# Three split passes in place of fp32 for one spread of a four-layer graph network

**Profile.** How to read it: one execution, slowest core, us unless ns; L and a number is a source line. 1 busy time by engine, 2 the same in 40 slices (tenths; PEclk the granted TensorE clock), 3 DMA queues, 4 the chain that set the end, 5 groups by cost and what they waited for, 6 DMA issues and landing times.

```text
span 176.0 us, 4161 instructions; the slowest of 8 cores (175.0 to 176.0 us)
## 1 busy us (share of the span) xinstructions
PE 171.0 (97%) x1361; PEld 167.7 (95%) x1361; DVE 138.8 (79%) x466; ACT 118.8 (68%) x277; POOL 89.3 (51%) x162
## 2 busy tenths in 40 slices
PE   7999999999999999999999999999999999999992
PEld 7777999999999999999999999999999999999992
DVE  1688999999898978988999977759567687746464
ACT  3459799869728858577986777467857747683620
POOL 2456897997259179363250235025900790596031
PEclk9999999999999999999999999999999999999999
DMA  5899998200000000000000000000100010012013
GB/s 142 227 318 337 266 207 258 73 4 0 0 4 2 0 0 4 0 6 0 0 0 6 0 4 0 0 0 4 60 2 4 4 60 4 0 60 108 15 60 119
DMA packets 5780, 10.35 MB, mean 59 GB/s; under 512 B 768, under 2 KB 2432, under 8 KB 5760
## 3 DMA queue, kind: packets, MB, share of 16 engines
q1 hardware_dynamic: 5616, 9.97, 18.9%
q10 hardware_dynamic: 144, 0.13, 0.2%
HBM read 8.00 MB, written 2.10 MB: 57 GB/s over the span
## 4 chain that ended last, share of the span: by engine, by line
PE 92%; DMA 3%; DVE 1%; POOL 1%; SPq 1%; issue 0%; DVEq 0%
PE bank L1028 24%; PE bank L1029 23%; PE bank L1030 23%; PE bank L1242 8%; PE bank L1046 6%; DMA given<-in_packed_dram 3%; PE bank L1254 2%; PE bank L1286 1%; PE bank L1278 1%; PE bank L1083 1%; PE bank L1074 1%; POOL rstd L434 1%; PE bank L1109 0%; PE bank L1089 0%; DVE stats L757 0%
## 5 line engine op out<-in xcount | busy, mean ns | idle before, releaser
L407 POOL TENSOR_SCALAR var_eps<-mean_var 128x2 f32<-128x2 f32 x30 | 8.5, 284 | 54.7 <-DVE mean_var L750 54.0
L1028 PE MATMUL bank<-w_hop_lo,hT_hi_s 128*128 128x256 f32 (+1 forms) x96 | 27.9, 291 | 0.0
L1029 PE MATMUL bank<-w_hop_hi,hT_lo_s 128*128 128x256 f32 (+1 forms) x96 | 26.9, 280 | 0.0
L1030 PE MATMUL bank<-w_hop_hi,hT_hi_s 128*128 128x256 f32 (+1 forms) x96 | 26.9, 280 | 0.0
L413 POOL TENSOR_TENSOR rstd<-var_eps,minus_half 128x2 f32<-128x2 f32 x30 | 22.6, 753 | 0.7
L742 DVE BATCH_NORM_STATS2 stats<-given 128x6 f32<-128x256 f32 x60 | 22.2, 411 | 0.4 <-DMA given<-in_packed_dram 0.2
L1028 PEld LDWEIGHTS bank<-w_hop_lo,hT_hi_s 128*128 128x128 f32 x96 | 18.1, 189 | 0.2 <-issue 0.2
L546 ACT ACTIVATE z_s<-given,shift,rstd 128x256 f32<-128x256 f32 x32 | 17.4, 594 | 1.1 <-POOL shift L427 1.1
L1029 PEld LDWEIGHTS bank<-w_hop_hi,hT_lo_s 128*128 128x128 f32 x96 | 18.1, 189 | 0.0
L1030 PEld LDWEIGHTS bank<-w_hop_hi,hT_hi_s 128*128 128x128 f32 x96 | 18.1, 188 | 0.0
L448 POOL TENSOR_TENSOR given<-sage_relu_s,given 128x512 f32<-128x512 f32 x8 | 10.5, 1307 | 8.8 <-ACT sage_relu_s L605 8.4
(11 more groups left out here) (187 smaller groups left out, 633.2 us busy)
## 6 DMA issues: line engine op xcount, KB each, us to landing
given<-in_packed_dram SPq DMA_DIRECT2D x4, 512.0 KB, 12.7
out_dram<-given SPq DMA_DIRECT2D x7, 256.0 KB, 2.1
z_s<-in_packed_dram SPq DMA_DIRECT2D x4, 256.0 KB, 10.6
given<-in_packed_dram SPq DMA_DIRECT2D x7, 128.0 KB, 7.1
given<-in_packed_dram SPq DMA_DIRECT2D x2, 384.0 KB, 8.3
hid_s<-in_packed_dram SPq DMA_DIRECT2D x2, 256.0 KB, 16.5
floored_s<-in_packed_dram SPq DMA_DIRECT2D x2, 256.0 KB, 10.8
qkv_s<-in_packed_dram SPq DMA_DIRECT2D x1, 384.0 KB, 7.9
```

What stands on the lines that cost most here:

```text
L1028: nc.tensor.matmul(out_ap, lh, rl, start=start, stop=False, skip_group_check=True)
L1029: nc.tensor.matmul(out_ap, ll, rh, start=False, stop=False, skip_group_check=True)
L1030: return nc.tensor.matmul(out_ap, lh, rh, start=False, stop=stop, skip_group_check=True)
```

**Timings so far.**

| | us |
|---|---|
| median of 2 runs | 177.84 (177.76 to 177.93) |
| the profiled execution | 177.78 |
| its span in the trace, slowest core | 176.0 |

**Computes.**

```python
def _layernorm(x, axis=-1, eps=1e-05):
    m = jnp.mean(x, axis=axis, keepdims=True)
    v = jnp.var(x, axis=axis, keepdims=True)
    return (x - m) / jnp.sqrt(v + eps)
...
    def _L2_gnn_ref(batch_graph, adj, W1, b1, W2, b2, W3, b3):
...
        def _gcn_layer(x, adj, W, b):
            support = jnp.einsum('bnf,fh->bnh', x, W)
            return jnp.einsum('bnm,bmh->bnh', adj, support) + b
        x = jax.nn.relu(_gcn_layer(batch_graph, adj, W1, b1))
        x = jax.nn.relu(_gcn_layer(x, adj, W2, b2))
        out = _gcn_layer(x, adj, W3, b3)
        return out
...
    h = jnp.maximum(_layernorm(x, axis=-1), 0.0)
    x = x + _L0_gnn_ref(h, adj, L0_gnn_W)
    h = jnp.maximum(_layernorm(x, axis=-1), 0.0)
    x = x + _L1_gnn_ref(h, adj, L1_gnn_W_qk, L1_gnn_W_v)
    h = jnp.maximum(_layernorm(x, axis=-1), 0.0)
    x = x + _L2_gnn_ref(h, adj, L2_gnn_W1, L2_gnn_b1, L2_gnn_W2, L2_gnn_b2, L2_gnn_W3, L2_gnn_b3)
    h = jnp.maximum(_layernorm(x, axis=-1), 0.0)
    x = x + _L3_gnn_ref(h, adj, L3_gnn_Wv, L3_gnn_bv, L3_gnn_aw, L3_gnn_ab, L3_gnn_Wk, L3_gnn_bk)
```

**Change tried.**

- near2 takes its input `hid` as two halves and uses the split adj^T that gcn0 and gcn1 use, in three passes a product.
- VectorE adds the bias to hid1 in place in PSUM, ScalarE writes relu of it to the high half, and a new VectorE step hid1_lo writes the low half. `hid` has one buffer of two halves, before two buffers.
- Weights 4 and 5 are staged in z3 and weight 6 and 7 in second_hT and second_y, where they were in hid and z3. The load of weight 6 waits for sage0 and sage1 of pair 1.
- The terms of the attention sums go to the bias buffers and to the stage, and those loads count on another semaphore.
- All sequences of steps and the banks are new; they list the same steps, and hid1_lo.

```diff
 DEPTH = {
-    "z2": 2, "near1": 1, "near2": 1, "hid2T": 1, "support": 1, "hid": 2, "z3": 2, "hT3": 3,
+    "z2": 2, "near1": 1, "near2": 1, "hid2T": 1, "support": 1, "hid": 1, "z3": 2, "hT3": 3,
...
@@ -221,7 +223,7 @@
         support = split_slots("support", [P, 2, feat])
         qk_prod = slots("qk_prod", [P, 2, att])
         prob = slots("prob", [P, P])
-        hid = slots("hid", [P, 2, feat])
+        hid = split_slots("hid", [P, 2, feat])
         spare = sb("spare", [P, feat])
         alpha = slots("alpha", [P, 2, P])
         transT = split_slots("transT", [P, 2, P])
@@ -236,11 +238,11 @@
 
         whole = fc * feat
         stage = [flat(qkv[1], whole), flat(z[2][1], whole), flat(qkv[0], fc * (2 * att + feat)), flat(z[2][0], whole),
-                 flat(hid[0], whole), flat(hid[1], whole), flat(z[3][0], whole), flat(z[3][1], whole),
+                 flat(z[3][0], whole), flat(z[3][1], whole), second_hT[:].rearrange("p g c n -> p (g c n)"), flat(second_y, whole),
                  flat(floored[1], whole)]
         bias_hops = [flat(alpha[0], feat), flat(alpha[1], feat), spare[:]]
         att_stage = floored[0]
-        att_terms = [second_hT[:].rearrange("p g c n -> p g (c n)"), second_y[:]]
+        att_terms = [bias_diff[:], minus_bias_diff[:]]
 
         bank = [ctx.enter_context(nc.psum_tensor(f"bank{i}", [P, 512], F32)) for i in range(BANKS)]
 
@@ -266,7 +268,7 @@
                    "var_eps3 rstd0 rstd1 rstd2 rstd3 z0 z1 z2 z3 deg deg_floor deg_inv rstd_deg "
                    "first_stats first_moments first_var_eps first_rstd first_rstd_deg first_z combined "
                    "adjT_hi adjT_split x1 x2 minus_max prob prob_inv prob_norm x2_bias x3_bias "
-                   "hid1 hid2_relu score expo row_inv trans att_col0 att_col1 y y_last")
+                   "hid1_bias hid1 hid2_relu score expo row_inv trans att_col0 att_col1 y y_last")
         for l in SCALED_BY_SCALAR:
             got |= each(f"minus_mean{l} shift{l}")
 
@@ -283,8 +285,8 @@
         w_landed = [sem(f"w_landed{i}") for i in range(7)]
         last_landed = sem("last_landed")
         w_landed += [last_landed, last_landed]
-        LAST_LOADS = DMA_INC * (2 + len(DEGREE_BY_TENSOR))
-        small_landed, hops_landed, att_landed = sem("small_landed"), sem("hops_landed"), sem("att_landed")
+        LAST_LOADS = DMA_INC * (4 + len(DEGREE_BY_TENSOR))
+        small_landed, hops_landed = sem("small_landed"), sem("hops_landed")
         out_landed = sem("out_landed")
         w_hi, w_lo, att_hi = sem("w_hi"), sem("w_lo"), sem("att_hi")
         att_summed, att_split = sem("att_summed"), sem("att_split")
@@ -320,7 +322,7 @@
         W_NEEDED = {("sage_y", 2): 1, ("self0", 2): 2, ("self1", 2): 2, ("qkv0", 0): 3, ("qkv1", 0): 3, ("hid1", 0): 4,
                     ("hid2", 0): 5, ("supp3", 0): 6, ("diff_y0", 0): 7, ("diff_y1", 0): 7, ("hop_z", 0): 8,
                     ("hop_a", 0): 9, ("hop_b", 0): 9}
-        STAGE_FREE = {"z2": 4, "hid": 6, "z3": 8, "floored": 9}
+        STAGE_FREE = {"z2": 4, "z3": 6, "floored": 9}
         SMALL_LOADS = 2
 
         def rows_of(name):
@@ -370,8 +372,10 @@
             load_given(7)
             load_weight(4)
             load_weight(5)
-            sp.dma_start(flat(att_stage, whole), rows_of("att_w")).then_inc(att_landed, DMA_INC)
-            sp.dma_start(att_vec_rows[:].rearrange("p a o -> p (a o)"), rows_of("bias_att")).then_inc(att_landed, DMA_INC)
+            sp.dma_start(flat(att_stage, whole), rows_of("att_w")).then_inc(last_landed, DMA_INC)
+            sp.dma_start(att_vec_rows[:].rearrange("p a o -> p (a o)"), rows_of("bias_att")).then_inc(last_landed, DMA_INC)
+            sp.wait_ge(mm["sage0"], 2)
+            sp.wait_ge(mm["sage1"], 2)
             load_weight(6)
             for i in range(hops):
                 sp.dma_start(bias_hops[i], rows_of(f"bias_hop{i}")).then_inc(hops_landed, DMA_INC)
@@ -504,7 +508,7 @@
                 nc.scalar.activation(w_halves[i][0][:, :, :], w_stage[i], ACT.Copy).then_inc(w_hi, 1)
 
             def attention_hi(_):
-                act.wait_ge(att_summed, 2)
+                act.wait_ge(att_summed, 3)
                 nc.scalar.activation(w_att[0], att_sums[:], ACT.Copy).then_inc(att_hi, 1)
 
             def take_hi(step, buffer, halves, users, func, *dims, held=None):
@@ -625,8 +629,9 @@
                                      accum_out=prob_sum[k][0:n, 0:1]).then_inc(got["prob"], 1)
 
             def hidden1(j):
-                act.wait_ge(read["hid1"], j + 1)
-                nc.scalar.activation(hid[j][:], hid[j][:], ACT.Relu).then_inc(got["hid1"], 1)
+                act.wait_ge(got["hid1_bias"], j + 1)
+                wait_slot(act, "hid", j, mm["near2"])
+                nc.scalar.activation(hid[j][0][:], view("hid1", j, 2, feat), ACT.Relu).then_inc(got["hid1"], 1)
 
             def hidden2(j):
 
@@ -709,20 +714,21 @@
 
             def attention_sums(_):
                 dve.wait_ge(small_landed, DMA_INC * SMALL_LOADS)
-                dve.wait_ge(att_landed, DMA_INC * 2)
+                dve.wait_ge(last_landed, LAST_LOADS)
                 for c in range(fc):
                     for side in range(2):
-                        last = nc.vector.tensor_tensor_reduce(att_terms[c][:, side, :], att_stage[:, c, :],
+                        last = nc.vector.tensor_tensor_reduce(att_terms[side], att_stage[:, c, :],
                                                               att_vec_rows[:, side, :], 1.0, 0.0, ALU.mult, ALU.add,
                                                               att_sums[:, c, side:side + 1])
-                last.then_inc(att_summed, 1)
-                dve.wait_ge(att_summed, 1)
-                nc.vector.tensor_tensor_reduce(att_terms[0], att_vec_rows[:, 0:2, :],
+                    last.then_inc(att_summed, 1)
+                    dve.wait_ge(att_summed, c + 1)
+                nc.vector.tensor_tensor_reduce(att_stage[:], att_vec_rows[:, 0:2, :],
                                                att_vec_rows[:, 2:3, :].to_broadcast([P, 2, feat]), 1.0, 0.0,
                                                ALU.mult, ALU.add, att_share[:]).then_inc(att_summed, 1)
 
             def diffusion_bias(_):
 
+                dve.wait_ge(att_summed, 2)
                 dve.wait_ge(hops_landed, DMA_INC * hops)
                 for i in range(1, hops):
                     other = bias_hops[0] if i == 1 else bias_diff[:]
@@ -890,14 +896,17 @@
 
             def hidden1(j):
                 dve.wait_ge(mm["hid1"], j + 1)
-                wait_slot(dve, "hid", j, mm["near2"])
-                if j < DEPTH["hid"]:
-                    dve.wait_ge(w_lo, STAGE_FREE["hid"])
                 if j == 0:
                     dve.wait_ge(small_landed, DMA_INC * SMALL_LOADS)
-                nc.vector.tensor_tensor(hid[j][:], view("hid1", j, 2, feat),
-                                        bias_hid1.unsqueeze(1).to_broadcast([P, 2, feat]),
-                                        ALU.add).then_inc(read["hid1"], 1)
+                v = view("hid1", j, 2, feat)
+                nc.vector.tensor_tensor(v, v, bias_hid1.unsqueeze(1).to_broadcast([P, 2, feat]),
+                                        ALU.add).then_inc(got["hid1_bias"], 1)
+
+            def hidden1_lo(j):
+                dve.wait_ge(got["hid1"], j + 1)
+                h, l = hid[j]
+                nc.vector.scalar_tensor_tensor(l[:], view("hid1", j, 2, feat), 0.0, h[:].bitcast(F32),
+                                               ALU.max, ALU.subtract).then_inc(read["hid1"], 1)
 
             def hidden2_lo(j):
                 dve.wait_ge(hi["hid2"], j + 1)
@@ -960,7 +969,7 @@
                     wait_slot(dve, "floored", j, got["y"])
                     if j < DEPTH["floored"]:
                         dve.wait_ge(w_lo, STAGE_FREE["floored"])
-                        dve.wait_ge(att_summed, 1)
+                        dve.wait_ge(att_summed, 3)
                     nc.vector.tensor_tensor(floored[j][:, g, :], view("hop_a" if g == 0 else "hop_b", j, feat), minus_bias_diff[:],
                                             ALU.max).then_inc(read[step], 1)
                 return do
@@ -986,7 +995,7 @@
                 "turn3": take_relu_lo("turn3", hT[3]),
                 "sage_y": sage_y_lo, "adj_k": adj_k, "logit_row": logit_row, "quotient": quotient,
                 "prob_col": prob_column, "attend": attend,
-                "near1": take_lo("near1", nearT["near1"], fc, 2, P), "hid1": hidden1,
+                "near1": take_lo("near1", nearT["near1"], fc, 2, P), "hid1": hidden1, "hid1_lo": hidden1_lo,
                 "near2": take_lo("near2", nearT["near2"], fc, 2, P), "hid2": hidden2_lo,
                 "supp3": take_lo("supp3", support, 2, feat),
                 "gcn0": gcn("gcn0", 0), "gcn1": gcn("gcn1", 1),
@@ -1241,6 +1250,19 @@
                         for c in range(fc):
```

(107 more changed lines are left out.)

**Estimate beforehand.** TensorE, busy for 97% of the span, was taken to bound the kernel where the change acts. The terms summed as 177.8 + 3.5 - 0.7 = 180.6 us, range 176.2 to 183.2.

**Outcome.** The kernel now needs 2.3% more time.

| | before | after |
|---|---|---|
| median, us | 178.11 | 182.19 |
| ratio, 95% interval | | 1.0232 (1.0189 to 1.0275) |
| span of the slowest core in the trace, us | 176.0 | 181.1 |

What follows compares the result with a forecast made beforehand.

Steps and rivals of the forecast that it cites:

- That the weight load, not the columns, sets a narrow pass: Second spread on TensorE: a 128-column split pass needs about 0.11 us for its load, so 96 passes take 10.6 us.
- The price of the old form: Second spread before, on TensorE: 64 fp32 instructions of 128 columns at 0.11 us each, 7.0 us in all.
- the exchange: Second spread on TensorE: 96 split passes in place of 64 fp32 instructions, 10.6 us, 3.5 more than before.
- The 0.7 us given back: First split pass behind fp32 work on TensorE lasts 0.36 instead of 0.28 us; eight such changes go, -0.7 us.
- VectorE's eight steps at nothing: VectorE gets eight more passes of about 0.68 us, 5.4 us in all, counted as nothing for the kernel's time.
- the sequences at zero: The new sequences and the later weight stage, put at zero, give or take 1 us.
- TensorE always has other work: During VectorE's eight added passes TensorE has other pairs' work, so nothing is counted for their 5.4 us.

**Why the prediction was right, and where its terms were off.**

**The main cause.** The kernel became slower because 96 split passes of 128 columns took the place of 64 fp32 instructions of 128 columns for the second spread (near2), and each of either kind costs TensorE 0.111 us, about the time of one weight load. The 32 added instructions are 32 x 0.111 = 3.6 us of the 4.1 us (ratio 1.0232, 1.0189 to 1.0275) that were measured. With the spread alone put back in fp32 the ratio to before fell to 1.0035 (0.9992 to 1.0078), 3.5 us less, and on one core the stretch from the first split pass to the last matmul by 3.4 us. The other 0.6 us go with the new sequences and stages.

**That the weight load, not the columns, sets a narrow pass: right as far as the columns go.** It was read from eight fp32 instructions of one column that still took 0.10 us each, and from the equal lengths of the split load and the fp32 load. A narrow split pass took 0.111 us where 0.11 was forecast. With two of three passes cut to 64 columns, the kernel stood at 1.025 times before, the same within the interval, and weight loads still started 0.11 us apart. That rules the columns out; that the load is the fixed cost that is left fits every row, but no run changed it. The Trainium skill, TensorE: Matmul & The Clock Gate, section LDWEIGHTS (loading the stationary operand), says that a load takes the number of its columns divided by 1.2, in ns; an estimate from it for 128 columns is 107 ns, and by that rule this trace agrees, with 0.11 us. The Trainium skill, TensorE: Matmul & The Clock Gate, section Weight-path perf modes — Fast Weight Load (FWL) and DoubleRow, says that the faster load is not used for FP32 input; no run here compares another type.

**The price of the old form: right.** 0.11 us for each of the 64 fp32 instructions was worked out from one stretch of eight, 7.0 us in all. Where fp32 work follows, a spread of eight took 0.89 us, 0.111 each and 7.1 in all. The forecast of 3.5 us for the exchange stands against 3.6 by this count and 3.5 from the spread put back.

**The 0.7 us given back: wrong, and this is the step that failed.** The forecast was that eight changes from fp32 work to split passes, some 0.08 us each, would go with the fp32 spread, because the first split pass behind fp32 work lasts 0.36 instead of 0.28 us. That pass does hold TensorE for 0.20 us where the next one holds it for 0.12. But the fp32 instruction ahead of it holds it for 0.03 and not 0.11: the split pass only starts earlier, 0.03 + 0.20 against 0.11 + 0.12 us, and a change costs nothing. So there was nothing to give back. The count was off as well: only five of the eight second spreads before were followed by a split pass, and the kernel before has 50 such changes, the one after 52, and the new order with this spread in fp32 54.

**VectorE's eight steps at nothing, and the sequences at zero: within their margin in the new order, not in the old one.** In the new sequences, leaving the low-half step out (VectorE busy 137.9 in place of 142.6 us) changed nothing that shows, 1.0048 against 1.0035. The sequences and stages were put at zero, give or take 1 us, and took some 0.6 to 0.9. In the sequences of before, with the low-half step placed by hand, the whole change took 187.95 us, and TensorE waited up to 1.9 us at a time for a PSUM bank that this step frees. So the forecast that TensorE always has other work holds only where the order was laid for it. That argument looked at the average load of VectorE, and what counts is whether TensorE's next step needs what the low-half step has yet to write or to free.

**The sum.** Forecast were 3.5 - 0.7 + 0 = 2.8 us more. Measured were 4.1: 3.5 for the exchange of passes, nothing given back, and 0.6 with the new sequences and stages; the last is the difference of the other two and not clear of noise. On one core the same two parts are 3.4 + 0.5 of 3.9 us. The two terms that were off, 0.7 and 0.6 us, add up to the 1.3 us between 180.6 and the 181.9 by the ratio, and the range was wide enough for both.
